# Gated cross-attention and ternary feed-forward on 8 cores: gates as one row, other load queues and new step orders

### What is the reference?

```python
# x [32, 100, 512], ctx [32, 361, 512], mask [32, 361], w1, w3 [1365, 512], w2 [512, 1365]
def ternary_quant(w):
    s = mean(abs(w))
    return clip(round(w / s), -1, 1) * s

scores = einsum('bsd,bmd->bsm', layernorm(x), ctx) / sqrt(512)
attn = softmax(where(mask[:, None, :], scores, -1e30))
x = x + tanh(g_xattn) * einsum('bsm,bmd->bsd', attn, ctx)
y = layernorm(x)
h = silu(y @ ternary_quant(w1).T) * (y @ ternary_quant(w3).T)
out = x + tanh(g_ffn) * (h @ ternary_quant(w2).T)
```

### Which lines change?

- The gates reach the chip as one row [1, 2] in place of [128, 2], and a matmul against a row of ones spreads them over the partitions. The tanh reads its result from PSUM and becomes ScalarE's first step.
- ScalarE issues the load of the first context tile (cT 0) at its start, while SyncE issues x 0, then mask, gates, x 1, cT 1 and the rest. Before, ScalarE issued mask and gates, and SyncE cT 0 after x 0 and x 1.
- The fillers: 12 at the head instead of 25, then 4 before x1T 0 and 8 before the first scores in place of 3; 2 instead of 8 ahead of the total of w1.
- Centring no longer waits for the step on the variance, and x1T 1 comes between the halves of scores 0. Scores and readouts are split so that other steps come between their parts: PT 0 before the last quarter of scores 1, PT k before the last third of readout k - 1.
- On ScalarE, resT 0 and sum 1 come before exp 3, and resT 1 before sum 3. On VectorE, x2lo 1 comes before sum 0.

```diff
...
-    ("x", 0), ("x", 1), ("cT", 0), ("cT", 1), ("x", 2), ("cn", 0), ("x", 3), ("cT", 2), ("cn", 1), ("cn", 3), ("cn", 2),
+    ("x", 0), ("mask", 0), ("gates", 0), ("x", 1), ("cT", 1), ("x", 2), ("cn", 0), ("x", 3), ("cT", 2), ("cn", 1), ("cn", 3), ("cn", 2),
...
-    ("mask", 0), ("x1T", 0), ("x1T", 1), ("fill", 3), ("scores_lo", 0), ("scores_hi", 0), ("mask", 1), ("scores", 1),
-    ("PT", 0), ("mask", 2), ("x1T", 2), ("readout", 0), ("PT", 1), ("mask", 3), ("scores", 2), ("readout", 1), ("cTT", 0),
-    ("x1T", 3), ("cTT", 1), ("x2T", 0), ("cTT", 2), ("cTT", 3), ("PT", 2), ("scores", 3), ("resT", 0), ("readout", 2),
-    ("PT", 3), ("x2T", 1), ("resT", 1), ("last_readout", 0), ("last_readout", 1), ("last_readout", 2), ("x2T", 2),
-    ("fill", 8), ("total", 0), ("resT", 2), ("fill", 6), ("up1_early", 0), ("up1_early", 1), ("x2T", 3), ("up1_early", 2),
+    ("gates", 0), ("mask", 0), ("mask", 1), ("fill", 4, 1), ("x1T", 0), ("fill", 8, 1), ("scores", 0, 0, 2), ("x1T", 1), ("scores", 0, 2, 4),
+    ("scores", 1, 0, 3), ("PT", 0), ("scores", 1, 3, 4), ("mask", 2), ("x1T", 2), ("readout", 0, 0, 2), ("PT", 1),
+    ("readout", 0, 2, 3), ("scores", 2, 0, 4), ("mask", 3), ("readout", 1, 0, 2), ("PT", 2), ("readout", 1, 2, 3),
+    ("cTT", 0), ("x1T", 3), ("cTT", 1), ("x2T", 0), ("cTT", 2), ("cTT", 3), ("resT", 0), ("scores", 3, 0, 4),
+    ("readout", 2, 0, 2), ("x2T", 1), ("PT", 3), ("readout", 2, 2, 3), ("resT", 1), ("readout", 3, 0, 3), ("x2T", 2),
+    ("fill", 2, 0), ("total", 0), ("resT", 2), ("fill", 6, 0), ("up1_early", 0), ("up1_early", 1), ("x2T", 3), ("up1_early", 2),
...
-    ("stats1", 0), ("stats1", 1), ("center1", 0), ("center1", 1), ("max", 0), ("stats1", 2), ("center1", 2), ("alpha", 0),
-    ("max", 1), ("stats1", 3), ("center1", 3), ("res", 0), ("max", 2), ("stats2", 0), ("norm2", 0), ("alpha", 1), ("res", 1),
-    ("stats2", 1), ("norm2", 1), ("alpha", 2), ("x2lo", 0), ("max", 3), ("sum", 2), ("sum", 0), ("res", 2), ("stats2", 2),
-    ("x2lo", 1), ("alpha", 3), ("norm2", 2), ("sum", 7), ("res", 3), ("mean", 0), ("x2lo", 2), ("clip", 0), ("half", 0),
-    ("stats2", 3), ("clip", 1), ("norm2", 3), ("clip", 2), ("x2lo", 3), ("clip", 3), ("sum", 8),
+    ("stats1", 0), ("stats1", 1), ("max", 0), ("stats1", 2), ("alpha", 0), ("max", 1), ("stats1", 3), ("res", 0), ("stats2", 0),
+    ("alpha", 1), ("max", 2), ("norm2", 0), ("res", 1), ("stats2", 1), ("alpha", 2), ("x2lo", 0), ("norm2", 1), ("max", 3),
+    ("sum", 2), ("x2lo", 1), ("sum", 0), ("res", 2), ("stats2", 2), ("alpha", 3), ("norm2", 2), ("res", 3), ("sum", 7),
+    ("mean", 0), ("x2lo", 2), ("half", 0), ("clip", 0), ("stats2", 3), ("clip", 1), ("norm2", 3), ("clip", 2), ("x2lo", 3),
+    ("clip", 3), ("sum", 8),
...
-    ("x1T", 0), ("x1T", 1), ("exp", 0), ("PT", 0), ("tanh", 0), ("exp", 1), ("x1T", 2), ("PT", 1), ("exp", 2), ("cTT", 0),
-    ("x1T", 3), ("cTT", 1), ("cTT", 2), ("cTT", 3), ("x2T", 0), ("PT", 2), ("exp", 3), ("sum", 1), ("resT", 0), ("PT", 3),
-    ("x2T", 1), ("sum", 3), ("sum", 5), ("sum", 4), ("sum", 6), ("x2T", 2), ("round", 0), ("round", 1), ("resT", 1),
+    ("tanh", 0), ("x1T", 0), ("x1T", 1), ("exp", 0), ("PT", 0), ("x1T", 2), ("exp", 1), ("PT", 1), ("exp", 2), ("PT", 2), ("cTT", 0),
+    ("x1T", 3), ("cTT", 1), ("x2T", 0), ("cTT", 2), ("cTT", 3), ("resT", 0), ("sum", 1), ("exp", 3), ("x2T", 1), ("PT", 3),
+    ("resT", 1), ("sum", 3), ("sum", 5), ("sum", 4), ("sum", 6), ("x2T", 2), ("round", 0), ("round", 1),
...
-    ("bias", 0), ("rs1", 0), ("bias", 1), ("bias", 2), ("rs1", 1), ("bias", 3), ("rs1", 2), ("gate", 0), ("gate", 1),
-    ("rs2", 0), ("gate", 2), ("rs1", 3), ("rs2", 1), ("gate", 3), ("rs2", 2), ("rs2", 3),
+    ("bias", 0), ("bias", 1), ("rs1", 0), ("bias", 2), ("rs1", 1), ("bias", 3), ("rs1", 2), ("gate", 0), ("gate", 1), ("rs1", 3),
+    ("rs2", 0), ("gate", 2), ("rs2", 1), ("gate", 3), ("rs2", 2), ("rs2", 3),
...
-CT_HALVES = ()
...
-    gates_in = nc.dram_tensor("gates", [P, 2], FP32, kind="ExternalInput").ap()
+    gates_in = nc.dram_tensor("gates", [1, 2], FP32, kind="ExternalInput").ap()
...
                     sp.dma_start(x_in[0:SR, k * D:(k + 1) * D], x[k]).then_inc(x_loaded[k], 16)
-                elif name in ("cT", "cT_lo", "cT_hi"):
-                    first, end = (DC // 2 * M if name == "cT_hi" else 0), (DC // 2 * M if name == "cT_lo" else DC * M)
-                    sp.dma_start(ctx_t_region[:, k * DC * M + first:k * DC * M + end], ctx_t[k][:, first:end])\
-                        .then_inc(cT_loaded[k][1 if name == "cT_hi" else 0], 16)
+                elif name == "cT":
+                    sp.dma_start(ctx_t_region[:, k * DC * M:(k + 1) * DC * M], ctx_t[k]).then_inc(cT_loaded[k], 16)
                 elif name == "cn":
...
                     sp.dma_start(mask_in[:, :], mask).then_inc(mask_loaded, 16)
+                elif name == "gates":
+                    sp.dma_start(gates_row[:, :], gates_in).then_inc(gates_loaded, 16)
                 elif name == "w1":
...
         def _(act):
-            act.dma_start(mask_in[:, :], mask).then_inc(mask_loaded, 16)
-            act.dma_start(gates[:, :], gates_in).then_inc(gates_loaded, 16)
+            act.dma_start(ctx_t_region[:, 0:DC * M], ctx_t[0]).then_inc(cT_loaded[0], 16)
...
                 if name == "tanh":
-                    act.wait_ge(gates_loaded, 16)
-                    act.activation(tgates[:, :], gates[:, :], ACT.Tanh).then_inc(tanh_ready, 1)
+                    act.wait_ge(gates_ready, 1)
+                    act.activation(tgates[:, :], Rb[:, 0:2], ACT.Tanh).then_inc(tanh_ready, 1)
                 elif name == "x1T":
...
-            def stats(k, src, bn, mv, done, times):
+            def moments(k, src, bn, mv):
+
                 dve.bn_stats(bn[k][:, :], src).then_inc(bn_chain, 1)
...
                 dve.wait_ge(bn_chain, bn_steps[0] + 2)
-                dve.tensor_scalar(mv[k][:, 1:2], mv[k][:, 1:2], EPS, times, ALU.add, ALU.mult).then_inc(done, 1)
                 bn_steps[0] += 2
...
                     dve.wait_ge(x_loaded[k], 16)
-                    stats(k, rows(k), bn1, mv1, stats1, float(D))
-                elif name == "center1":
-                    dve.wait_ge(stats1, k + 1)
+                    moments(k, rows(k), bn1, mv1)
                     dve.tensor_scalar(xh[k][:, :], rows(k), mv1[k][:, 0:1], None, ALU.subtract).then_inc(xh1_ready, 1)
+                    dve.tensor_scalar(mv1[k][:, 1:2], mv1[k][:, 1:2], EPS, float(D), ALU.add, ALU.mult).then_inc(stats1, 1)
                 elif name == "max":
...
                     dve.wait_ge(x1_ready, k + 1)
-                    stats(k, x1[k][:, :], bn2, mv2, stats2, 1.0)
+                    moments(k, x1[k][:, :], bn2, mv2)
+                    dve.tensor_scalar(mv2[k][:, 1:2], mv2[k][:, 1:2], EPS, None, ALU.add).then_inc(stats2, 1)
                 elif name == "norm2":
...
         def _(pe):
-            def warm_up():
-                pe.matmul(Ub[0][:, 0:2 * P], shares[:, :].bitcast(FP16)[:, 0:P], shares[:, :].bitcast(FP16),
+            def warm_up(bank_):
+                pe.matmul(bank_[:, 0:2 * P], shares[:, :].bitcast(FP16)[:, 0:P], shares[:, :].bitcast(FP16),
                           start=True, stop=True)
...
             pe.wait_ge(shares_ready, 1)
-            for _ in range(25):
-                warm_up()
+            for _ in range(12):
+                warm_up(Ub[1])
...
-            def readout(k, m):
+            def readout(k, first, end):
                 i = k % 2
-                if m == 0:
+                if first == 0:
                     pe.wait_ge(cn_loaded[k], 16)
                     pe.wait_ge(probT_ready, k + 1)
+                    if k == 1:
+                        pe.wait_ge(tanh_ready, 1)
                     if k >= 2:
                         pe.wait_ge(x1_ready, k - 1)
-                last = pe.matmul(readout_bank[i][0:S, :], probT[i][0:m_rows[m], m, :], cn[k][0:m_rows[m], m, :],
-                                 start=m == 0, stop=m == MC - 1)
-                if m == MC - 1:
+                for m in range(first, end):
+                    last = pe.matmul(readout_bank[i][0:S, :], probT[i][0:m_rows[m], m, :], cn[k][0:m_rows[m], m, :],
+                                     start=m == 0, stop=m == MC - 1)
+                if end == MC:
                     last.then_inc(readout_ready, 1)
...
                     pe.wait_ge(xT1_ready, k + 1)
+                    if k < LOADED_T:
+                        pe.wait_ge(cT_loaded[k], 16)
                 for c in range(first, end):
...
                         pe.wait_ge(cTT_ready, (k - LOADED_T) * DC + c + 1)
-                    elif c == 0 or c == DC // 2 and k in CT_HALVES:
-                        pe.wait_ge(cT_loaded[k][1 if c else 0], 16)
                     last = pe.matmul(score_bank[i][0:S, 0:M], xT1[i][:, c, :], cT[k][:, c, :], start=False, stop=c == DC - 1)
...
                     last.then_inc(scores_ready, 1)
+
+            def spread_gates():
+
```

(36 more changed lines are left out.)

### What does the profiler show before the change?

The page is one execution under the profiler, slowest core; times in us unless marked ns, Lnnn a source line. Parts: engine busy times, 40 slices in busy tenths (PEclk is TensorE's granted clock), DMA queues, the critical chain, the costliest instruction groups (busy, mean ns, idle before and its releaser), DMA issues.

```text
span 89.2 us, 1404 instructions; the slowest of 8 cores (87.4 to 89.2 us)
## 1 busy us (share of the span) xinstructions
PE 83.4 (93%) x490; PEld 50.9 (57%) x490; DVE 53.7 (60%) x120; ACT 48.3 (54%) x86; POOL 20.9 (23%) x42
## 2 busy tenths in 40 slices
PE   5995899999999999978999999999999999999980
PEld 3654435535467536565875466655565666665570
DVE  0291008193567889967389939999789926502350
ACT  2304003251149099966799999997769699300000
POOL 4268000510064110102000000000489744800000
PEclk9999659999999999999999999999999999999999
DMA  2989999999999999999996100000000000001322
GB/s 37 221 225 275 299 280 280 365 391 334 359 301 327 307 333 349 316 297 338 340 351 251 51 13 0 0 0 7 0 0 0 0 0 0 0 7 45 136 95 92
DMA packets 4264, 15.66 MB, mean 176 GB/s; under 512 B 609, under 2 KB 1506, under 8 KB 3618
## 3 DMA queue, kind: packets, MB, share of 16 engines
q1 hardware_dynamic: 4112, 15.58, 54.2%
q10 hardware_dynamic: 146, 0.00, 0.1%
HBM read 14.76 MB, written 0.82 MB: 175 GB/s over the span
## 4 chain that ended last, share of the span: by engine, by line
PE 86%; DMA 8%; issue 1%; SPq 1%; DVE 0%
PE Ub L706 29%; PE Ub L729 13%; DMA ctx_t_region<-ctx_t 8%; PE Sb L638 8%; PE Rb L624 6%; PE Ub L624 6%; PE Ub L638 6%; PE Ub L600 5%; PE Rb L706 5%; PE Sb L729 4%; PE Ub L587 2%; PE Ub L673 1%; SPq L305 1%; PE Ub L649 1%; PE Sb L613 0%
## 5 line engine op out<-in xcount | busy, mean ns | idle before, releaser
L706 PE MATMUL Ub<-x2hi,wq 128*128 128x400 f16 (+3 forms) x88 | 25.5, 310 | 0.8 <-issue 0.8
L706 PE MATMUL Ub<-x2lo,wq 128*128 128x400 f16 (+3 forms) x88 | 25.6, 310 | 0.0
L377 POOL TENSOR_TENSOR w_region<-gf,w_region 128x400 f16<-128x400 f32 (+1 forms) x11 | 10.4, 971 | 25.5 <-ACT w_region L455 25.5
L729 PE MATMUL Ub<-w_region,w_raw 128*128 128x400 f16 (+5 forms) x88 | 12.2, 291 | 0.0
L706 PEld LDWEIGHTS Ub<-x2hi,wq 128*128 128x128 f16 (+1 forms) x88 | 8.8, 101 | 5.9 <-DVE x2lo L548 0.8
L706 PEld LDWEIGHTS Ub<-x2lo,wq 128*128 128x128 f16 (+1 forms) x88 | 8.7, 100 | 4.4
L729 PEld LDWEIGHTS Ub<-w_region,w_raw 128*128 128x128 f16 (+1 forms) x88 | 8.2, 98 | 4.4
L587 PE MATMUL Ub<-shares 128*128 128x256 f16 x42 | 7.8, 356 | 1.0 <-POOL shares L333 1.0
L638 PE MATMUL Sb<-ctx_t_region,xT 128*100 128x361 f32 x16 | 7.0, 594 | 1.3 <-DMA ctx_t_region<-ctx_t 1.3
L510 DVE TENSOR_SCALAR wq<-q_ring 128x1536 f16<-128x1536 int16 (+3 forms) x10 | 4.8, 479 | 3.8 <-ACT q_ring L405 3.7
L455 ACT ACTIVATE w_region<-gf 128x400 f16<-128x400 f32 (+1 forms) x11 | 5.5, 530 | 2.9 <-DVE gf L573 2.9
(11 more groups left out here) (85 smaller groups left out, 134.7 us busy)
## 6 DMA issues: line engine op xcount, KB each, us to landing
ctx_n_region<-ctx_n SPq DMA_DIRECT2D x4, 768.0 KB, 16.1
ctx_t_region<-ctx_t SPq DMA_DIRECT2D x3, 722.0 KB, 9.7
w_raw<-w SPq DMA_DIRECT2D x2, 1024.0 KB, 25.3
ctx_t_region<-w SPq DMA_DIRECT2D x2, 1024.0 KB, 18.4
w_region<-w SPq DMA_DIRECT2D x1, 1280.0 KB, 22.1
x_in<-x SPq DMA_DIRECT2D x4, 224.0 KB, 6.8
w_region<-w SPq DMA_DIRECT2D x1, 768.0 KB, 23.9
out_t<-x_in SPq DMA_DIRECT2D x3, 200.0 KB, 1.9
```

Of the source, the lines that this page charges most:

```text
L377: pool.tensor_tensor(glo[own, c, :], gf[c % HRING][own, :], ghi[own, c, :], ALU.subtract).then_inc(glo_ready, 1)
L706: last = pe.matmul(Ub[pos % NU][0:cols, first:end], wq[n][:, at:at + cols], part[:, d, first:end], start=d == 0 and part is x2hi, stop=d = ...
L729: last = pe.matmul(Yb[i][:, 0:end - first], wq[2][own, at:at + P], part[own, c, first:end], start=c == 0 and part is ghi, stop=c == HC - 1 ...
```

### What were the times without the change?

| | before |
|---|---|
| time, median of 3 | 91.48 us |
| span of the profiled execution, slowest core (core 1) | 89.2 us |
| spans of the 8 cores | 87.8, 89.2, 88.1, 87.4, 88.3, 87.7, 87.8, 88.2 us |
| mean granted TensorE clock, core 1; core 3; the others | 0.981; 0.998; 1.000 |
| PE busy, core 1 | 83.4 us (93%) |
| DVE, ACT, POOL busy, core 1 | 53.7, 48.3, 20.9 us |
| granted clock of core 1 in 9 to 11 us, in 11 to 14 us | 0.65, 0.66 |
| first up projection starts, core 1; core 4 | 39.94 us; 39.01 us |
| DMA engines' busy share, core 1, 7 to 9 us; 20 to 30 us; 50 to 88 us | 0.95; 0.99; 0.06 |

### What was predicted before the run?

TensorE, paced by loads until about 39 us, then gapless, so the slowest core's first up projection sets the time. 0.93 + 0.65 - 0.4 would be 1.2 us; limited by the sums of w1, 0.7 counted: 90.8 us, range 89.7 to 92.1.

### Faster or slower?

Change in run time: +5.2%.

The changed kernel takes 96.64 us (median of 4 executions, 96.06 to 97.75) against 91.44 us before (91.11 to 91.97): 1.052 times the time, 95% interval 1.045 to 1.059. It is 5.2 us slower, outside the range that was given. Executions in which cores ran slower at a lower granted clock are left out of the ratios and of the medians of the experiments: one of 105.94 us of the changed kernel with its loads put back, one of the kernel with cT 0 cut, and seven of the fourteen of the kernel before that ran beside them.

A forecast was written before the change was run, and what follows sets the result against it.

The forecast's parts named there:

- With cT 0 beside x 0 I expect its scores at about 8.0 us: Core 1, TensorE: scores of batch 0 start at about 8.0 us instead of 9.22, at full clock, finished before 11 us.
- Core 1 gains about 1.7 us: Scores of batch 1 in core 1, started at 13.77 us before, gain about 1.7 us; half is lost before the feed-forward.
- The new orders put at 0.4 us of loss: ScalarE: exp 3 behind sum 1's wait for w1 starts at about 32 us, not 29.69, delaying later steps; 0.4 us lost.
- Six fillers fewer are worth 0.65 us: TensorE, ahead of the total of w1: six fillers fewer save 6/8 of about 0.87 us, 0.65 us.
- The strongest way to slower: With 12 head fillers TensorE has gaps, runs early work at half speed, meets later exp 3: 92.6 us; over 1% slower: 0.22.
- Core 1's slow stretch counted as a saving of 0.93 us: Core 1's batch 0 scores took 4.33 us at clock about 0.65; speeding its early work brings first up projection 0.93 us earlier.

### Why was the prediction wrong?

The prediction was 90.8 us (89.7 to 92.1); 96.64 us were measured, against 91.44 before. The main cause: the first context tile, cT 0, was given to ScalarE's queue at the same moment as x 0 on SyncE's, and made x 0 late on the shared DMA engines. x 0 landed at 5.79 to 7.46 us instead of 3.57 to 3.91. With cT 0 alone moved back to SyncE's queue x 0 landed at 3.28 to 3.64 us and the kernel took 94.54 us: 2.1 of the 5.2 us. With all loads put back it took 93.9. The second cause is in the new orders: with the loads put back and two steps restored (x2lo 1 on VectorE after the statistics of batch 2, resT 0 on TensorE after the scores of batch 3) it took 92.45 us, 1.5 us less (1.1 against the kernel before that ran beside each). From the first transposes of the context to the first up projection TensorE took 14.3 us before, 16.4 after, and 14.9 with these two steps restored.

- **"With cT 0 beside x 0 I expect its scores at about 8.0 us": this step failed.** It counted what cT 0 gains by an earlier issue and nothing for what x 0 loses. All scores of batch 0 need the centred and transposed x 0, and they started at 10.40 to 12.87 us. x 0 has rows of 2,048 B, cT 0 of 5,776 B. While both were under way ScalarE's queue moved 42 packets and SyncE's 47 (core 4, 2.5 to 4.2 us; a packet of the profile is a row here), so that cT 0 took 0.24 MB and x 0 only 0.10, and x 0 landed at 7.34 us when cT 0 was nearly there (8.0). With cT 0 cut into rows of 1,444 B (144 packets became 576) x 0 landed at 4.23 to 5.52 us. But cT 0 landed at about 12.3 us in core 4, TensorE waited 4.56 us for it and then ran all scores of batch 0 at half speed, and the kernel took 98.8 us. The Trainium skill says in "DMA: Bandwidth & Descriptors", section "Queues, rings and completion order", that each engine takes turns between its queue rows at packet granularity. The trace agrees for the load as it was, row against row. With the cut load the counts were 203 to 88, which even turns by row do not explain.
- **"Core 1 gains about 1.7 us" at the scores of batch 1: failed with it.** They started at 14.56 to 16.07 us, held up by TensorE's own late work and no longer by the load of cT 1. Core 4 had been 1.8 us ahead of core 1 there (11.98 against 13.77), not 1.7. The share of this gain that was to reach the end, 0.93 us, was read against a core that is no fair measure: core 4 alone took 15.0 us from its first transposes of the context to the first up projection, all others, core 1 too, 14.3. The six others had their first up projection at 38.14 to 38.96 us, 1.0 to 1.8 ahead of core 1.
- **The new orders put at 0.4 us of loss: direction right, size and mechanism wrong.** Exp 3, the exponential of batch 3 on ScalarE, was to stand behind sum 1, a piece of the sums of w1, and its wait for w1. In core 4 sum 1 started at 32.55 us with w1 there, and exp 3 waited for the row maximum. Only with the loads and two steps restored did it stand behind sum 1, for 1.0 us, and the transposes of its result on TensorE (PT 3) waited 0.29 us for it. What cost time were two other places where a list is worked off in order. VectorE waited 1.22 us for ScalarE with x2lo 1, while sum 0 and res 2 (the residual of batch 2), whose readout was done, stood behind it; that became a wait of 1.39 us before x2T 2 (the transposes of batch 2's second norm), ahead of the total of w1. And resT 0, transposes of batch 0 that now come before the scores of batch 3, waited 0.87 us for x2lo 0 to free its bank. With these two steps restored the first wait fell to 0.45 us, the second vanished, and the stretch from the first transposes of the context to the first up projection fell from 16.45 to 14.9 us in every core. The new orders and fillers as a whole cost 2.4 us (93.9 against 91.5 with the loads put back), not 0.4.
- **"Six fillers fewer are worth 0.65 us": mis-sized, 0.2 us.** These are the fillers ahead of the total of w1, the matmul that adds up its sums. From x2T 2 to the total of w1 core 4 took 1.25 us before (35.89 to 37.14) and 1.03 after (42.05 to 43.08). The total then waited for VectorE's last sum of w1, which ended at 42.97 us, and x2T 2 itself had become 1.39 us late.
- **The strongest way to slower, cold early work with 12 fillers at the head (92.6 us): it happens, as the smaller part.** The 8 fillers ahead of scores 0 took 0.214 us each (1.71 us from 11.16 to 12.87) where fillers took 0.11 each later. With the loads and both steps restored, core 0 ran the first half of scores 0 in 2.70 us and ended at 90.0, core 3 in 1.43 us and ended at 87.8. That kernel is 1.3 us slower than the one before. Some 0.6 us of it lie in the stretch behind the first transposes of the context (14.9 against 14.3 us, in every core), the rest ahead of it; that this rest is the clock was read from traces and not isolated. The fillers ahead of scores 0 are not the fault: without them the kernel took 97.44 us. The Trainium skill, "TensorE: Matmul & The Clock Gate", Part 1, says that the array runs at 1.2 GHz when it has been idle and at 2.4 when busy; 256 columns in 0.214 and in 0.107 us are these two.
- **Core 1's slow stretch counted as a saving of 0.93 us: a real cost, but the change did not remove it.** Of 14 further executions of the kernel before, 13 had at least one core with a mean granted clock of 0.981 or less, not always the same, and the slowest core was one of them each time; the 14th took 90.03 us, the least of all. The profiled execution of the changed kernel had 1.000 in all cores, and yet every one took at least 3.4 us longer than the slowest before. Its three other executions, with three or four cores at 0.982 or less, took 96.52 to 97.75 us.

The losses nearly add up: loads alone on the kernel before +3.1 us (94.66 against 91.5), all but the loads +2.4 us (93.9 against 91.5), together 5.5 against 5.2 us. This is in part chance, as the old orders on VectorE also let the first transposes wait for x 1.

### What carries over to other kernels?

Before a load is moved to a second queue, ask what shares the engines with it: the load that the first computation waits for should be alone until it has landed, and beside a queue of short rows a queue of long rows takes the larger share of the bytes. In a list worked off in order, a step that waits costs whatever stands behind it; look for the ready step that is furthest from its place. A load that lands earlier is not yet a gain: with cT 0 cut, x 0 came up to 3 us earlier, and the wait that this opened on TensorE cost more in speed than it gave. Whether the 12 fillers at the head instead of 25 cost anything was not tried alone; judge such a change by the slowest core.

### What did the runs show of the hardware?

- Two queues issued at the same time shared the DMA engines row against row for rows of 5,776 and 2,048 B (42 to 47 packets), but not for rows of 1,444 and 2,048 B (203 to 88). In both cases the queue that carried cT 0 moved more bytes (0.24 to 0.10 and 0.27 to 0.14 MB). The packet count of a load was its rows and 16 more: 144 for 128 rows, 576 for 4 times 128.
- The granted clock in the profile's rows read 1.00 for 0 to 5 us in core 4 of the changed kernel, while the fillers there took 0.21 us each, half of the full rate: a column at 1.00 does not say that TensorE has come up to speed. Where it had been at full speed and fell back, the column did show it: 0.51 for 12.4 to 18 us with cT 0 cut, after a wait of 4.56 us. The mean duration of equal matmuls shows both; the first row is the start of the changed kernel, the second the stretch with cT 0 cut:

```profile
0.00:5.00 5.00, 2.74 (x12) 1.64 (x12) 0.00 (x0) 1.28 (x1) 1.25 (x12) 1.00 0.57 127
...
12.38:18.00 5.62, 5.62 (x13) 3.06 (x14) 0.00 (x0) 0.50 (x1) 0.00 (x0) 0.51 1.00 327
```

These are rows of the windows view: stretch, its length, then busy time and count of PE, PEld, DVE, ACT and POOL, granted clock, DMA share, GB/s. In the first, 12 matmuls take 2.74 us, the last one's end included.
